# The own rows of a gathered tile: from a product with the identity on TensorE to two additions on VectorE

## What was changed

The last product of each slot tile is left out, and the eighteenth slot product closes the bank. VectorE waits for that product, adds the halves as before, and then adds the high and the low part of the tile's own rows to the sum, in two further instructions that wait for one another; only the last of them releases TensorE. `link` signals a semaphore at an instruction's end and waits for it.

```diff
@@ add_slot (TensorE)
                     nc.tensor.matmul(sum_psum[1][j % 2], HOT[:, n % HOTS, 0:NODE], GATHERED[:, q % RING, s % PER, :],
-                                     start=k == 0, stop=False).then_inc(slot_used, 1)
-                    if k == SLOTS - 1:
-                        nc.tensor.matmul(sum_psum[1][j % 2], IDENTR[0:NODE, 0:NODE], H2[0:NODE, DENSE + j, :],
-                                         start=False, stop=True).then_inc(summed_slots, 1)
+                                     start=k == 0, stop=k == SLOTS - 1).then_inc(slot_used, 1)
@@ add_halves (VectorE)
                     else:
-                        dve.wait_ge(summed_slots, SLOT_TILES * layer + n + 1)
+                        dve.wait_ge(slot_used, SLOTS * (SLOT_TILES * layer + n + 1))
                     wait_count(dve, sum_turned[side], TILES_OF[side] * layer + n)
-                    v.tensor_reduce(SUM[side], sum_psum[side][n % 2].rearrange("q (h d) -> q d h", h=2), AX.X, ALU.add)\
-                        .then_inc(sum_ready[side], 1)
+                    halves = v.tensor_reduce(SUM[side], sum_psum[side][n % 2].rearrange("q (h d) -> q d h", h=2), AX.X,
+                                             ALU.add)
+                    if side == 0:
+                        halves.then_inc(sum_ready[0], 1)
+                    else:
+                        link(halves)
+                        own = H2[0:NODE, DENSE + n, :].bitcast(F32)
+                        link(v.tensor_tensor(SUM[1], SUM[1], own[:, 0:D], ALU.add))
+                        v.tensor_tensor(SUM[1], SUM[1], own[:, D:2 * D], ALU.add).then_inc(sum_ready[1], 1)
```

More of the change, by code:

```diff
@@ L390, in build @@
         staged_moved = [sem(f"staged_moved{i}") for i in range(2)]
-        summed_slots = sem("summed_slots")
         sum_ready, sum_turned, z_kept, z_counted, z_out = map(
```

## The program it belongs to

```python
def _gin_conv(x, src, dst, n, W1, b1, gamma, beta, W2, b2):
    agg = jax.ops.segment_sum(x[src], dst, num_segments=n)
    h = x + agg
    h = jax.nn.relu(_batchnorm(h @ W1 + b1, gamma, beta))
    return jax.nn.relu(h @ W2 + b2)
...
h = _batchnorm(x, g0, b0)
h = _gin_conv(h, src, dst, n, W1a, b1a, g1, bt1, W1b, b1b)
h = jax.nn.relu(h)
h = _gin_conv(h, src, dst, n, W2a, b2a, g2, bt2, W2b, b2b)
```

## Baseline

| | |
|---|---|
| median of 3 runs | 2338.8 us (2338.2 to 2343.02) |
| profiled execution | 2337.2 us, span 2335.5 us |
| busy in the span: PE, DVE, POOL | 2178.9, 1255.0, 1146.3 us |
| first layer's sums, 157 to 709 us: PE, DVE, POOL busy of 552 | 543.69, 375.66, 385.66 us, clock 0.99 |
| second layer's sums, 795 to 1261 us: PE, DVE, POOL busy of 466 | 455.39, 159.86, 341.06 us, clock 1.00 |
| GpSimd idle before gathers of the first layer: issue / for TensorE's slot products | 83.2 us (273 times) / 57.7 us (86 times) |
| GpSimd idle before gathers of the second layer: issue / for TensorE's slot products | 99.0 us (325 times) / 10.4 us (34 times) |
| TensorE waits in all for gathers / for the sums to be transposed | 9.0 us (10 times) / 1.6 us (2 times) |

### Profiler output for the unedited kernel

The page is one execution under the profiler, slowest core; times in us unless marked ns, Lnnn a source line. Parts: engine busy times, 40 slices in busy tenths (PEclk is TensorE's granted clock), DMA queues, the critical chain, the costliest instruction groups (busy, mean ns, idle before and its releaser), DMA issues. The chain is left out here.

```text
span 2335.5 us, 40149 instructions
## 1 busy us (share of the span) xinstructions
PE 2178.9 (93%) x13540; PEld 1861.8 (80%) x13541; DVE 1255.0 (54%) x3058; ACT 1227.2 (53%) x2172; POOL 1146.3 (49%) x1033
## 2 busy tenths in 40 slices
PE   1689999999999899999998989999999999999997
PEld 1466666666678777777776888989999999999997
DVE  7677776777644333333334875564455554555443
ACT  2776666666644444444443754455445444455443
POOL 2726777777750277777773237880023322333222
PEclk9999999999999999999999999999999999999998
DMA  6368888888876688888887613320133333233222
GB/s 139 103 213 257 265 270 261 266 264 260 269 245 231 206 263 281 278 275 272 278 279 216 150 49 107 106 75 22 39 80 80 79 79 82 44 79 80 44 45 36
DMA packets 188525, 389.28 MB, mean 167 GB/s; under 512 B 30893, under 2 KB 114655, under 8 KB 187528
## 3 DMA queue, kind: packets, MB, share of 16 engines
q0 software_dynamic: 86560, 219.08, 34.4%
q1 hardware_dynamic: 75478, 137.24, 18.7%
q10 hardware_dynamic: 26386, 31.68, 4.2%
HBM read 276.40 MB, written 111.41 MB: 166 GB/s over the span
## 5 line engine op out<-in xcount | busy, mean ns | idle before, releaser
L720 POOL DMA_INDIRECT gathered_parts<-table,gnn x720 | 726.7, 1009 | 416.0 <-issue 182.2
L1185 PE MATMUL PS<-parts,counts 125*125 125x512 f32 x3000 | 903.9, 407 | 6.8 <-ACT counts L924 6.8
L1185 PEld LDWEIGHTS PS<-parts,counts 125*125 125x125 f32 x3000 | 545.2, 188 | 117.6 <-issue 5.1
L1627 DVE TENSOR_SCALAR slot_hot<-gnn 128x125 fp32r<-128x125 f32 x720 | 218.6, 306 | 384.7 <-PE PS L1198 383.3
L797 POOL DMA_INDIRECT out<-H,TOKEN x104 | 186.1, 1790 | 451.2 <-DVE TOKEN L1895 418.3
L1045 ACT ACTIVATE FT<-PS,B 128x256 f32<-128x256 f32 x416 | 174.1, 473 | 300.8 <-PE PS L1354 292.4
L888 ACT CAST staged_counts<-PS 128x500 uint8<-128x500 f32 (+1 forms) x390 | 240.8, 623 | 162.0 <-PE PS L1121 159.3
L1368 PE MATMUL PS<-weight,slot_gelu_parts 128*128 128x256 f32 x2496 | 311.9, 284 | 7.8 <-DVE slot_gelu_parts L1877 7.8
L1368 PEld LDWEIGHTS PS<-weight,slot_gelu_parts 128*128 128x128 f32 x2496 | 302.2, 190 | 9.7 <-DVE slot_gelu_parts L1877 9.7
L1354 PE MATMUL PS<-slot_feat_parts,weight 128*128 128x256 f32 x2496 | 308.2, 283 | 0.5 <-issue 0.2
L1198 PE MATMUL PS<-gathered_parts,slot_hot 128*125 128x512 f32 x720 | 295.2, 410 | 9.3 <-DMA gathered_parts<-table,gnn 9.0
(11 more groups left out here) (231 smaller groups left out, 2417.8 us busy)
## 6 DMA issues: line engine op xcount, KB each, us to landing
kept_counts<-staged_counts SPq DMA_DIRECT2D x30, 781.2 KB, 5.4
table<-parts SPq DMA_DIRECT2D x50, 448.0 KB
slots<-gnn ACTq DMA_DIRECT2D x54, 265.0 KB, 5.2
H<-slots SPq DMA_DIRECT2D x51, 265.0 KB, 2.8
z<-gnn SPq DMA_DIRECT2D x100, 125.0 KB, 4.0
restaged_counts<-kept_counts SPq DMA_DIRECT2D x15, 781.2 KB, 6.4
staged_counts<-kept_counts SPq DMA_DIRECT2D x15, 781.2 KB, 6.8
gathered_parts<-table,gnn POOLq DMA_INDIRECT x720, 4.4
```

The costliest lines, as they stand in the source:

```text
L720: nc.gpsimd.indirect_dma_start(out=GATHERED[:, q % RING, s % PER, :].bitcast(F32), out_offset=None, in_=tables[layer], in_offset=bass.Indi ...
L1185: t = nc.tensor.matmul(sum_psum[0][i % 2], A32[0:NODE, h, :], H2[0:NODE, h, :], start=h == 0, stop=h == TILES - 1)
L1627: v.tensor_scalar(HOT[:, n % HOTS, 0:NODE], IOTAN, DREL[:, s:s + 1], None, ALU.is_equal)\
```

## Expected

It took TensorE to bound the first layer and gathers the second. Of 4.8 us saved in the first it kept about 2.5, nothing in the second, with perhaps 0.4 us added at the end: 2336.8 us, between 2333.0 and 2340.5.

## On the chip

About level: a run takes 0.23% more time than it did.

The changed kernel took 2345.58 us (median of 11 runs, 2341.29 to 2351.07). The kernel before took 2340.21 us in the same session (11 runs, 2338.2 to 2345.82). The ratio is 1.0023, with a 95% interval of 1.0013 to 1.0033: slower by 3.0 to 7.7 us. The profiled execution after took 2348.43 us (span 2346.7), before 2337.2.

A forecast was written before the change was run, and what follows sets the result against it.

The forecast's parts named there:

- no change as the likeliest case: Whole kernel: a time within 0.2% of before, chance 0.81; faster by over 0.2% had 0.12, slower 0.07.
- most tiles should not wait: First layer, TensorE at the transposes: count builds give VectorE's chain about 0.4 us more, keeping about 2.5 of 4.8 us.
- the strongest way to a slower kernel: First layer: window builds hold up VectorE's chain, TensorE stands 0.4 us or more per tile; about 2342 us, slower 0.07.
- The additions: VectorE, per slot tile: two of 256 columns, about 0.35 us each, plus some 0.04 us per hand-over, 0.8 us together.
- the bound: Second layer: 360 gathers at 946 ns, each with 0.305 us of issue, make 450 us; a faster TensorE only waits.
- the wait: Second layer, transpose: TensorE arrives at about 1012.6, the sum at about 1012.9; some 0.3 us, as much as it saves.
- the last tile's chain: Very end of the second layer, where the chain is exposed: perhaps 0.4 us added.
- GpSimd needs the same 450 us in the first layer: First layer: GpSimd needs 450 us out of 526, so TensorE sets the pace.
- The rival that VectorE's extra load delays its other work: Posed for the later transposes: 0.9 us more per tile keeps the first layer at 544 us or more, time 2343 to 2346.
- A longer program on VectorE: Posed in the follow-ups, code behind the layers: program length moves code loading; 2 to 6 us with 80 more, 3 to 9 with 40.

## Review

### Why the prediction was wrong

The prediction was 2336.8 us, between 2333.0 and 2340.5, and no change as the likeliest case, from 2338.8 before. Measured were 2345.58 us, 0.23% slower (0.13 to 0.33%) than the 2340.21 us of the kernel before in the same session.

**The main cause of the outcome: in the first layer the sum comes too late for the transpose, which TensorE reaches in its fixed order, and TensorE stands there longer than the product that it was spared.** Twenty products with the identity took 5.2 us of TensorE's first layer before, counted from each start to the one before it. Counted in the same way, the steps to the transposes took 8.2 us more after the change, and all other steps together 0.3 us more: 3.2 us lost (542.52 to 545.75). The test is the changed kernel with the transposes four steps later and everything else the same: the first layer fell to 540.52 us and the time to 0.9994 of before (0.9986 to 1.0003), while that shift alone, without the change, left 1.0000 and 542.50 us. 3.2 us in the first and 1.0 in the second layer make 4.2 of the measured 5.4 us, whose interval is 3.0 to 7.7; with the change in the first layer alone, that layer was 3.1 us longer again.

**The step that failed: "most tiles should not wait" in the first layer.** The prediction reckoned that the builds of counts give the chain on VectorE 0.4 us more there, and kept 2.5 of the 4.8 us saved; the layer lost 3.2. It counted what TensorE does between the last product of a tile and its transpose, and for VectorE's other work there it took off a lump. In fact TensorE lost 0.18 to 0.97 us at the transposes of 13 of the 20 tiles. Where VectorE had to build a window (operands for the counts, 0.43 and 0.67 us) ahead of the reduction, this began 1.41 us behind the tile's last slot product, not 0.69 as in the second layer. Such a tile had 0.33 us to spare before. The additions, 0.92 us with their hand-overs, and the 0.24 us by which TensorE now comes earlier took 1.16 us from that. Five of the twenty tiles lost 0.88 to 0.97 us each, 4.5 us of the 5.2 saved on twenty; eight others lost 0.18 to 0.61 us, 2.5 us together. The prediction named this as the strongest way to a slower kernel, with 0.4 us or more per tile and 2342 us, and gave a loss of over 0.2% a chance of 0.07. The size of that rival was right as a mean, 8.2 us on twenty tiles, though the tiles differ widely.

**The additions were sized too short.** Half of the 0.69 us of 512 columns, 0.35 us, was put down for 256 columns; they took 0.425 us. The two durations give, as an estimate, 0.267 us for 256 columns and 0.158 us for each instruction besides. The Trainium skill has this in VectorE: DVE Perf Modes, section "The TRN2 errata — SBUF-src ops pay a fixed extra latency per instruction": an fp32 addition of N columns takes (N+151)/0.96 ns, which it found exact at 512 and 2048. An estimate by that formula is 424 ns for 256 and 691 ns for 512; the trace agrees, with medians of 425 and 692 ns, the latter for a subtraction with one operand in PSUM. Two additions were thus 0.15 us longer than reckoned. That is a small part of the 0.9 us at the tiles that lost most; over the 13 tiles it is an estimated 2 us.

**In the second layer the prediction was right about the bound and about the wait.** It held that 360 gathers at 1.25 us set this layer and that TensorE would wait some 0.3 us per tile, as much as it saves. At one tile read closely TensorE stood 0.41 us, net 0.2 us lost; over the layer the steps to the transposes took 7.2 us more against 4.8 saved, and the gathers kept their 450 us. With the transposes later, TensorE saved 4.8 us of products there and waited 4.8 us more ahead of the slot products, whose operands are gathered: nothing could be gained in this layer. The layer became 1.0 us longer (466.38 to 467.39). Of that, 0.3 us lie behind the last slot product, where 0.4 was expected for the last tile's chain, 0.5 in the gathers, and 0.3 ahead of the first gather, where kernels differ by as much anyhow. The 28 gathers during which an addition ran took 0.971 us on average, the others 0.947; the gathers' stretch was 450.0 to 450.4 us in the three kernels with additions in this layer and 449.3 to 449.5 in the five without. Why they are longer isn't shown.

**One reading was wrong without changing the outcome.** The prediction held that GpSimd needs the same 450 us in the first layer. Its gathers were busy for 385.7 us there, not 341, which with 0.305 us of issue each makes some 495 of 526 us. TensorE waited for none of them in the first layer, so it did set the pace.

**The rival that VectorE's extra load delays its other work** has a smaller share. With the transposes late enough, 2.0 of 4 us expected were gained in the first layer; there TensorE still lost about 2.5 us at the transposes compared with the same shift without the additions. The two traces show 2.2 of it at two dense tiles, whose sums VectorE forms behind a slot tile's additions and a window build: each cost TensorE 1.1 us more.

**A longer program on VectorE is not the cause.** With 80 or 40 instructions more on VectorE and none of the work the kernel took 0.9995 and 0.9998 of before. A shorter program on TensorE alone wasn't tried, but the changed kernel with its transposes later has the same instructions on every engine and lost nothing. With only the first layer changed it took 1.0039 (1.0026 to 1.0052), of which the layers explain some 3.7 us (3.1 and 0.6); the other 5 or so stay unexplained: in its profiled execution 9.7 us lie behind both layers, 5.3 of them where TensorE waited 5.0 us in place of 2.2 for VectorE.

### What to carry to other kernels

Taking work off the busiest engine pays only if what replaces it is ready when that engine, now earlier, comes for it. Count the room from the consumer's place in its own order and from everything that stands ahead of the producer in its order, and do so in each stage, because other work shares the engine there. If the room is short, move the consumer: four steps took back the whole loss here, though no clear gain was left: 2.0 us in the first layer, and none in the second, where gathers set the pace.

### What was not expected of the hardware

An addition of 256 columns took 0.425 us where a subtraction of 512 took 0.692: half the columns are 61% of the time. And a wait of TensorE costs more than the profile's idle time says: where a transpose waited "0.26" and "0.72" us, the starts of the records show 0.41 and 0.89 us. Idle time is counted from the modelled end of a product, 0.40 us after its start, and the next one could have started 0.235 us after it.
